# Attention scores computed once, exponentiated head by head and turned by TensorE

### What is the reference?

```python
q, k = rope(LN(x) @ Wq), rope(LN(x) @ Wk); v = LN(x) @ Wv
scores = where(causal, q @ k.T * DH ** -0.5, -1e9)
out = softmax(scores) @ v
geo = where(causal, (q[..., :3] @ dirs)[:, None] * (k[..., :3] @ dirs)[None, :], -1e9)
out = out + scales * (softmax(geo) @ v - out)
x = x + out @ Wo
x = x + wkv(time_decay, time_first, LN(x), ctx)
x = x + quantised_hadamard_ffn(LN(x))
```

### Which lines change?

The transposed scores, their mask, the turning of the maxima and the subtraction matmuls are gone. The row maxima, scaled by -SCALE on VectorE (`less`), are the bias of eight exponentials, one for each head, which read `scores` from PSUM and write `p_ts` to SBUF. TensorE turns the eight 128x128 blocks into the PSUM region that held `scoresT`, and ScalarE copies them to `e_s`. The order of work in the bodies of all four engines and the stages that a unit goes through are new as well, and so some semaphore counts.

```diff
+                def exp_scores(u, p):
+                    need(act, A["sc"], u + 1)
+                    need(act, A["nb"], u + 1)
+                    need(act, A["tp"], u - 1)
+                    for h in range(H):
+                        nc.scalar.activation(p_ts[p][:, h * P:h * P + P], scores[:, h * P:h * P + P], ACT.Exp, scale=SCALE,
+                                             bias=less[p][:, h:h + 1]).then_inc(A["ps"], 1)
+                def turned_weights(u, p):
+                    need(act, A["tp"], u + 1)
+                    need(act, A["pn"], u - 1)
                     need(act, A["pd"], u - 1)
-                    nc.scalar.activation(e_s[p][:, :], scoresT[:, :], ACT.Exp, scale=SCALE).then_inc(A["es"], 1)
+                    nc.scalar.copy(e_s[p][:, :], p_turn).then_inc(A["es"], 1)
...
-                def turn_max(u, p):
-                def mask_turned(u, p):
-                def score_turned(u, p):
-                def less_max(u, p):
+                def turn_weights(u, p):
+                    need(pe, A["ps"], 8 * (u + 1))
+                    need(pe, A["qkT"], min(u + 2, NB))
                     need(pe, A["es"], u)
                     for g in range(KVH):
+                        for i, r in enumerate(ORDER):
+                            h = g * REP + r
+                            mm = nc.tensor.transpose(p_turn[:, (g * REP + i) * P:(g * REP + i + 1) * P],
+                                                     p_ts[p][:, h * P:h * P + P], ident[:, :])
+                    mm.then_inc(A["tp"], 1)
...
+                def less_max(u, p):
+                    need(dve, A["mx"], u + 1)
+                    need(dve, A["ps"], 8 * (u - 1))
+                    nc.vector.tensor_scalar(less[p][:, :], mx[p][:, :], -SCALE, None, ALU.mult).then_inc(A["nb"], 1)
```

More of the change, by code:

```diff
@@ L31 @@
 ROWS = 80
-MROWS = 68
 ORDER = (0, 2, 1, 3)
@@ L175, in decoder_layer @@
             qkT = sa("a_qkT", [P, 512])
-            mx = sa("a_mx", [P, KVH, 64])
-            m_row = sa("a_m_row", [MROWS, P])
+            mx = sa("a_mx", [P, H])
+            less = sa("a_less", [P, H])
+            p_ts = sa("a_p_ts", [P, H * P])
             k_row = sa("a_k_row", [ROWS, P])
@@ L210, in decoder_layer @@
             scores = wide[:, 0, :]
-            scoresT = wide[:, 1, :]
+            p_turn = wide[:, 1, :]
             geo = wide[:, 2, :]
             turn, pj = bank[0], bank[1]
-            turn_qk = wide[:, 0, 0:512]
-            m_turn = wide[:, 0, 0:P]
+            turn_qk = wide[:, 1, 0:512]
             rows = wide[:, 2, 512:512 + 3 * P]
@@ L220, in decoder_layer @@
             yt = bank[1][:, C:2 * C]
-            names = ("st t1 xT proj rc rs vs qq qk tq qkT dq red rw krow scan M gd sc mx mr mrow nm es geo eg pd pn ln inv "
+            names = ("nb ps tp t1 xT proj rc rs vs qq qk tq qkT dq red rw krow scan M gd sc mx es geo eg pd pn ln inv "
                      "att wo x1 bst agg bve rsb bxn kt e en ev evn se sev dnm num lnb invb y yt x2 st6 mv ve rstd").split()
@@ L237, in _ @@
                         for d, src in ((cos_t[:, :], t["cos"]), (sin_t[:, :], t["sin"]),
-                                       (dirs[:, :], t["dirs"]), (diag_mask[:, :], t["diag"]), (pick_neg[:, :], t["pick"]),
+                                       (dirs[:, :], t["dirs"]), (diag_mask[:, :], t["diag"]),
                                        (mask_ts[:, :], t["mask_ts"]), (mask_st[:, :], t["mask_st"])):
@@ L274, in _ @@
                     nc.gpsimd.memset(q_end[p][:, :, 16:64], 0.0).then_inc(s_kz, 1)
-                    nc.gpsimd.memset(mx[p][:, :, REP:64], 0.0).then_inc(s_kz, 1)
-                pool.wait_ge(s_kz, 12)
+                pool.wait_ge(s_kz, 10)
                 pool.wait_ge(s_init, N_INIT)
@@ L330, in body @@
                 def body(a, b, c, d, e, f, g):
-                    if d is not None:
-                        deviation2(*d)
+                    if f is not None:
+                        deviation2(*f)
                     if a is not None:
@@ L335, in body @@
                         keys(*a)
[L336 to L340, removed]
+                        diagonal(*a)
+                    if f is not None:
+                        history(*f)
+                        present(*f)
                 pipeline(pool, NB, 7, NB, body)
@@ L396, in key_rows @@
                     nc.scalar.copy(k_row[p][:, :], rows[0:ROWS, 2 * P:3 * P]).then_inc(A["krow"], 1)
[L398 to L401, removed]
                 def exp_scores(u, p):
-                    need(act, A["nm"], u + 1)
+                    need(act, A["sc"], u + 1)
[6 more added lines that the diff above has]
+                    need(act, A["tp"], u + 1)
                     need(act, A["pn"], u - 1)
                     need(act, A["pd"], u - 1)
-                    nc.scalar.activation(e_s[p][:, :], scoresT[:, :], ACT.Exp, scale=SCALE).then_inc(A["es"], 1)
+                    nc.scalar.copy(e_s[p][:, :], p_turn).then_inc(A["es"], 1)
                 def exp_geo(u, p):
@@ L457, in body @@
                         rows_of_x(*a)
[L458 to L463, removed]
-                    if d is not None:
-                        max_rows(*d)
-                        exp_geo(*d)
-                        exp_scores(*d)
-                    if c is not None:
[L469 to L475, removed]
+                    if b is not None:
+                        key_rows(*b)
+                    if g is not None:
+                        exp_history(*g)
+                        exp_present(*g)
+                    if c is not None:
+                        exp_scores(*c)
+                    if b is not None:
+                        turned(*b)
+                    if a is not None:
+                        values(*a)
+                    if d is not None:
+                        log_sums(*d)
+                    if g is not None:
+                        log_context(*g)
+                    if d is not None:
+                        inverse_sums(*d)
+                    if g is not None:
+                        inverse_context(*g)
+                    if b is not None:
+                        exp_geo(*b)
+                    if c is not None:
+                        turned_weights(*c)
                 pipeline(act, NB, 7, NB, body)
@@ L484, in turn_x @@
                     need(pe, A["xT"], u)
-                    need(pe, A["att"], u - 4)
+                    need(pe, A["att"], u - 3)
                     pe.wait_ge(s_xin[u // 4], 16)
@@ L499, in project @@
                     need(pe, A["vs"], u)
-                    need(pe, A["x1"], u - 2)
-                    need(pe, A["x2"], u - 4)
+                    need(pe, A["ln"], u - 3)
+                    need(pe, A["x1"], u - 4)
+                    need(pe, A["x2"], u - 6)
                     if u == 0:
@@ L514, in turn_rotated @@
                     need(pe, A["qk"], u + 1)
-                    need(pe, A["mrow"], u)
+                    need(pe, A["qkT"], u)
+                    need(pe, A["es"], u - 1)
                     for j in range(2):
@@ L530, in mask_scores @@
                 def mask_scores(u, p):
-                    need(pe, A["qkT"], u + 1)
                     need(pe, A["mx"], u)
+                    need(pe, A["ps"], 8 * u)
                     if u == 0:
                         pe.wait_ge(s_cst, 1)
-                        pe.wait_ge(s_cld, 7 * 16)
+                        pe.wait_ge(s_cld, 6 * 16)
                     for g in range(KVH):
@@ L549, in score @@
                     mm.then_inc(A["sc"], 1)
-                def turn_max(u, p):
-                    need(pe, A["mx"], u + 1)
-                    nc.tensor.transpose(m_turn[0:MROWS, :], mx[p][:, :, :].rearrange("t g n -> t (g n)")[:, 0:MROWS],
-                                        ident[:, :]).then_inc(A["mr"], 1)
-                def mask_turned(u, p):
+                def turn_weights(u, p):
+                    need(pe, A["ps"], 8 * (u + 1))
+                    need(pe, A["qkT"], min(u + 2, NB))
                     need(pe, A["es"], u)
                     for g in range(KVH):
-                        nc.tensor.matmul(scoresT[:, g * 512:g * 512 + 512], ident_b[:, :], mask_st[:, :],
-                                         start=True, stop=True)
-                def score_turned(u, p):
[L563 to L569, removed]
-                def less_max(u, p):
[L572 to L578, removed]
+                        for i, r in enumerate(ORDER):
[3 more added lines that the diff above has]
+                    mm.then_inc(A["tp"], 1)
                 def mask_geo(u, p):
@@ L583, in mask_geo @@
                     need(pe, A["eg"], u)
-                    need(pe, A["en"], 2 * (u - 1))
+                    need(pe, A["en"], 2 * (u - 4))
                     for g in range(KVH):
@@ L607, in sums @@
                     need(pe, A["eg"], u + 1)
-                    need(pe, A["rs"], 2 * min(u + 3, NB))
```

(82 more changed lines are left out.)

2 lines of the change are left out of this document (removed).

### Where does the old version spend its time?

How to read it: one execution, slowest core, us unless ns; L and a number is a source line. 1 busy time by engine, 2 the same in 40 slices (tenths; PEclk the granted TensorE clock), 3 DMA queues, 4 the chain that set the end, 5 groups by cost and what they waited for, 6 DMA issues and landing times. The chain is left out here.

```text
span 393.1 us, 7518 instructions
## 1 busy us (share of the span) xinstructions
PE 339.8 (86%) x2390; PEld 230.0 (58%) x2390; DVE 261.4 (66%) x754; ACT 213.4 (54%) x410; POOL 171.5 (44%) x207
## 2 busy tenths in 40 slices
PE   4886698979999999999999982587779999999774
PEld 1453444646565656555655541365569899887663
DVE  3354363776666867765767636148998999999442
ACT  1133546346755575557655662254556778766443
POOL 2123044145324432444134222105997897798700
PEclk9999989999999999999999987678989999999999
DMA  7970000000000000000000000000000000000000
GB/s 229 276 288 3 0 15 2 15 14 2 13 15 16 1 15 13 15 17 1 15 13 16 15 1 0 0 2 1 2 0 14 17 28 14 15 28 28 29 27 29
DMA packets 13735, 12.21 MB, mean 31 GB/s; under 512 B 2016, under 2 KB 13024, under 8 KB 13696
## 3 DMA queue, kind: packets, MB, share of 16 engines
q1 hardware_dynamic: 13696, 11.72, 9.7%
HBM read 9.62 MB, written 2.10 MB: 30 GB/s over the span
## 5 line engine op out<-in xcount | busy, mean ns | idle before, releaser
L292 POOL TENSOR_TENSOR a_q<-a_rot_c,a_rot_s 128x256 f32<-128x256 f32 x16 | 11.6, 724 | 73.8 <-DVE a_rot_s L725 73.8
L975 POOL TENSOR_TENSOR c_h<-c_h 128x512 f32<-128x512 f32 x32 | 40.0, 1277 | 6.9 <-DVE c_h L1292 6.9
L984 POOL TENSOR_TENSOR c_h<-c_h 128x512 f32<-128x512 f32 x32 | 39.9, 1274 | 0.0
L328 POOL TENSOR_TENSOR b_rstd<-b_ve,neg_half 128x1 f32<-128x1 f32 x16 | 8.8, 547 | 66.4 <-DVE b_ve L826 66.4
L1166 PE MATMUL wide<-had,c_h 128*128 128x128 f32 x256 | 32.6, 282 | 2.7 <-DVE c_yo L1338 2.7
L1166 PEld LDWEIGHTS wide<-had,c_h 128*128 128x128 f32 x256 | 30.8, 197 | 4.4 <-issue 4.4
L627 PE MATMUL bank<-w_o,a_att 128*128 128x256 f32 x128 | 30.4, 380 | 3.1 <-DVE w_o L776 2.3
L1273 DVE SCALAR_TENSOR_TENSOR c_z<-wide,w_step,c_s_row 128x512 f32<-128x512 f32 x32 | 23.9, 746 | 9.6 <-PE wide L1142 8.4
L627 PEld LDWEIGHTS bank<-w_o,a_att 128*128 128x128 f32 x128 | 24.1, 190 | 9.9 <-DVE a_att L794 3.0
L322 POOL TENSOR_TENSOR a_g_diag<-a_g_max,diag_mask 80x512 f32<-80x512 f32 x16 | 24.9, 1554 | 11.2 <-DVE a_g_max L787 11.2
L1142 PE MATMUL wide<-c_q_T,w_tern_all 128*128 128x256 bf16 x192 | 29.2, 288 | 0.7 <-DVE c_z L1273 0.6
(11 more groups left out here) (162 smaller groups left out, 887.1 us busy)
## 6 DMA issues: line engine op xcount, KB each, us to landing
x_res<-in_x SPq DMA_DIRECT2D x4, 512.0 KB, 6.1
b_vT<-in_ctxT SPq DMA_DIRECT2D x16, 128.0 KB, 2.4
out<-c_yo SPq DMA_DIRECT2D x16, 128.0 KB, 1.7
w_raw_all<-in_wg SPq DMA_DIRECT2D x1, 1024.0 KB, 7.5
w_raw_all<-in_wu SPq DMA_DIRECT2D x1, 1024.0 KB, 9.5
w_raw_all<-in_wd SPq DMA_DIRECT2D x1, 1024.0 KB, 11.6
w_o_raw<-in_Wo SPq DMA_DIRECT2D x4, 128.0 KB, 6.0
w_in<-in_Wq SPq DMA_DIRECT2D x1, 256.0 KB, 3.5
```

What stands on the lines that cost most here:

```text
L975: nc.gpsimd.tensor_tensor(h2[:, q, s, :], h1[:, q, :], h1[:, q + 2, :], ALU.subtract if s else ALU.add).then_inc(d_l2[q][s], 1)
L984: nc.gpsimd.tensor_tensor(h3[p][:, s, o, :], h2[:, 0, s, :], h2[:, 1, s, :], ALU.subtract if o else ALU.add).then_inc(d_l3[s], 1)
```

### How long did it take before?

| | |
|---|---|
| median of 3 runs | 396.51 us (394.7 to 397.88) |
| profiled execution: its time, its span | 394.91 us, 393.1 us |
| TensorE matmul busy | 339.8 us (86%) |
| VectorE, ScalarE, GpSimd busy | 261.4, 213.4, 171.5 us |
| turning of the maxima (L553), mean of one in 100:200 us | 302 ns |
| exponential into `e_s` (L407), the same mean | 1013 ns |
| exponential into `e_g` (L413), the same mean | 1022 ns |
| copy of the maxima (L401), the same mean | 261 ns |
| granted TensorE clock, mean | 0.961 |

### What happened to the run time?

The edit saved 5.7% of the run time.

| | before | after |
|---|---|---|
| median | 396.70 us (4 runs, 394.7 to 397.88) | 373.64 us (4 runs, 372.5 to 375.61) |
| span of the profiled execution | 393.1 us | 372.7 us |
| TensorE matmul busy | 339.8 us | 313.4 us |
| ScalarE busy | 213.4 us | 237.3 us |
| VectorE busy | 261.4 us | 265.3 us |

The ratio is 0.9429, with a 95% interval of 0.9369 to 0.9489. The forecast was 373 us. Medians are over all runs of a kernel, while ratios leave out its slow runs, those more than 1.5% above its fastest. The second stage (feed-forward) did not change: from the start of the first stage's last addition to the end of the span it takes 148.8 us before and 148.5 us after, so of the 20.4 us between the two spans 20.1 lie in the first stage.

What follows compares the result with a forecast made beforehand. TensorE was taken to bound the attention stage: 14 x 2.0 = 28 us saved, less 6 for waits and 1 to 2 at the drain, some 22 gained. Predicted 373 us, 363 to 388 in 8 of 10 cases.

Steps and rivals of the forecast that it cites:

- some 22: Attention stage: the us gained in all, from 28 us less 6 for waits and 1 to 2 at the drain.
- the first two sequences and the last: Attention stage: latency rules there, so of 16 sequences the forecast counted 14 x 2.0 = 28 us.
- TensorE's net saving: TensorE per sequence: about 2.9 us removed, eight transposes of 0.9 to 1.0 us added; net about 2.0 us less.
- New waits: TensorE and ScalarE, nearly full in program order, wait for each other: 0.4 us allowed per sequence, 14 x 0.4 = 6.
- ScalarE as a narrow second bound: ScalarE per sequence: 2.0 us more on about 8.0, so 10.0 or a little above; TensorE still bounds, but narrowly.
- The danger named for a slower outcome: ScalarE's eight exponentials make TensorE wait over 2.5 us a period: 13.3 us, about 404 us; chance of slower 0.07.
- The start: First two sequences of the attention stage: latency rules, so no gain counted.
- The full rounds: Sequences bound by TensorE: 14 x 2.0 = 28 us gained, less 14 x 0.4 = 6 for waits.
- The drain: End of the attention stage: 1 to 2 us lost to the longer chain maximum, bias, exponentials, transposes, copy.

### Why was the prediction right, and which of its terms were not?

The time was forecast well (373 against 373.64 us), and the main cause is the one that was forecast: in the attention stage TensorE's amount of work sets the round, and the change takes work from it. Two kernels show it. With the transposed scores and the subtraction put back into the new kernel (2.15 us of matmuls a round), TensorE was busy 99.86 of 100 us, the round went from 11.48 to 13.07 us and the kernel from 373.64 to 404.80 us. With the same two pieces taken out of the old kernel, in its old order, the round went from 12.83 to 11.66 us and the kernel from 396.42 to 377.28 us, 19 us of the 23.

That the forecast came within 1 us is luck, for two reasons. The sum does not give 373 us: 14 rounds of 2.0 us, less 14 waits of 0.4, less 1 to 2 at the drain make 20.4 to 21.4 us and not "some 22", so 375 to 376 us from the median of 396.51. And it leaves out the first two sequences and the last, which are three of sixteen and leave 13, about 377 us. Besides, its terms for start, full rounds and drain missed in both directions, as said below.

**TensorE's net saving, forecast as 2.0 us a round: right.** TensorE's own work fell from 12.83 us to 10.92 us (13.07 less the 2.15 put back), 1.91 us. From start to start, the four removed pieces held TensorE for 1.07, 1.09, 0.43 and 0.23 us, and the eight transposes hold it for 0.93 us, forecast 0.9 to 1.0 from the distance of two neighbouring pairs.

**New waits, forecast as 0.4 us a round: 0.56 us.** The visible part is 0.37 us before the transposes of q, which wait for ScalarE's copy of the turned weights. So a round gave 1.35 us at full clock and not 1.6.

**ScalarE as a narrow second bound: its load was right, the meaning of it was not.** It rose from 8.0 to 9.6 us a round (41.65 of 50 us busy over 130:180 us), forecast about 10.0. But what counted was only the stretch of the round from the matmuls that sum the weights to ScalarE's copy of the turned weights. One exponential in place of eight took 1.16 us from ScalarE and left the round at 11.48 us (372.88 us in all). Moving two activations of 0.80 and 0.72 us, which belong to other work, from ahead of the copy to behind it gave a round of 11.30 us. The danger named for a slower outcome, that the eight exponentials make TensorE wait, did not arise, since the transposes come some 2.6 us after the last of them.

The eight exponentials themselves took 2.18 us together and about 400 ns each. The Trainium skill, page "ScalarE: Activation LUTs", section "What ACT_TABLE_LOAD costs", gives about 280 ns + 0.833 ns per column with a bias operand, and neighbours overlapping by about 93 ns. For 128 columns that is 387 ns by the page, near the 397 ns measured, but by that overlap an estimate for eight is 2.44 us; the measured string is shorter, and the measurement decides.

**The start, where no gain was counted: a loss of up to 5.3 us.** The pipeline was full (the seventh unit's x on TensorE) at 63.50 us before and at 68.80 us after. Two more kernels, with the same orders and one small piece of ScalarE's work moved, had 65.75 us in the old order and 66.89 in the new, so the loss is 1 to 5 us. The search for the fifth unit's maximum did come 15.4 us earlier (84.02 to 68.64 us), but the new order makes a unit's scores two rounds earlier in its way, and this is no gain of time. Removing TensorE's work does speed up the start: with the two pieces out of the old order the pipeline was full at 56.17 us. The new order, which fills it with more work, takes that back.

**The full rounds: 13.3 us gained in nine.** From the seventh unit's x to the sixteenth's it took 119.55 us before and 106.28 us after; the forecast's 1.6 us a round makes 14.4. (It counted fourteen such rounds, 22 us, and so booked 8 us on rounds of the start and the drain.) The closeness is partly luck: nine rounds of 1.35 us are 12.2, two rounds of the old kernel still had waits in them (14.78 and 14.94 us, 4.1 us over the rest), and two of the new one lost 3.3 us. The first of these, 13.41 us, held VectorE's row statistics for four units, which the old order had hidden and which cost 1.9 us here at a clock of 1.00. With ScalarE's two activations moved, the same round took 13.22 us with the clock at 1.00 throughout. The next round took 12.88 us, 1.4 us more than the others, with the clock at 0.50 over 118:120 us.

**The drain, forecast as 1 to 2 us lost: 12.2 us gained, the largest miss.** From the sixteenth unit's x to the last addition it took 61.29 us before and 49.14 us after. The forecast looked at the longer chain of bias, exponentials, transposes and copy. It put at nothing that the new order makes a unit's scores in the second round of its way and not in the fourth, so that less is left when the last unit has entered: TensorE is busy 35.34 us there and not 53.34. With the two pieces put back into the new order this part took 54.65 us; with them taken out of the old order it took 60.76 us. So the order gave 6.6 us of it even with the work put back, and the smaller work, worth 0.5 us here in the old order, gave 5.5 us more in the new. Which of the moved pieces did it was not tried.

Together these parts give -5.3 + 13.3 + 12.2 = 20.1 us in the two profiled executions; the medians lie 23 us apart.

**What the new order is for.** It hides waits in the full rounds and shortens the end. The old order had the projection right behind the transposes of y, and once the matmuls between them were gone it waited 0.68 us for VectorE in every round. Hence the old order, with 2.16 us of TensorE work removed and no transposes added, had a longer round (11.66 us) than the new order with the transposes (11.48 us). Whether the order alone costs or gains was not measured: the kernel with the two pieces put back (404.80 us against 394.97 us for the kernel before beside it) still had some 0.24 us more TensorE work in a round than the old one, and its profiled execution lost some 4.6 us at a lower clock early on (an estimate: groups of matmuls that took 9.8 us there and take 5.2 us at full clock).

### What carries over to other kernels?

Where an engine is busy 99% of a stage, sum what a change takes from it and adds to it in start-to-start times, and expect part of the saving to come back as waits that the removed work had covered (here 0.56 of 1.91 us in the new order, 0.99 of 2.16 us in the old); look at which result the next instruction needs and how long ago it was made. A second engine's total load says little; find the half of the round in which it leads, since 1.16 us off elsewhere was worth nothing. Price start and drain by themselves, and where a change moves a step to another round, measure them at a step that stays in its round. By the search for the maximum, which had moved by two rounds, start, full rounds and drain seemed to give 15.4, 10.9 and -6.2 us; by the step that opens a unit they gave -5.3, 13.3 and 12.2 us. Ask also what a busier schedule no longer hides: VectorE's statistics cost nothing before and 1.9 us after.

### What did the runs show of the hardware?

TensorE's granted clock can fall in a periodic pattern that follows the round. In the old order with three of four matmuls of the transposed scores and seven of eight of the subtraction left out, TensorE was busy 19.79 of 20 us, with short gaps at the same places of each round. Yet the clock was 0.83 over 140:160 us and 1.00 over 160:180 us. With the clock at its lower level (1.2 of 2.4 GHz, 0.50 over 155:157 us) for part of each round, the projection took 2.31 us and not 1.53, and a round took 13.55 us and not 11.95. A small saving (0.86 us a round) can thus all but vanish. With the two pieces removed fully the clock stayed at 1.00 from 60 to 200 us, though the gaps were longer (45.60 of 50 us busy). What decides between the two was not tried.

A matmul that contracts over 4 partitions costs as much as one over 64: 283 and 285 ns for 128 columns, and 16 weight loads of either kind took 0.97 us. The Trainium skill, page "TensorE: Matmul & The Clock Gate", section "Step-by-step: what each phase is for", says of weight loads that the row count does not matter; the trace agrees. This is why subtracting eight maxima by matmul had cost as much as a set of scores.
